# Two-layer transformer stack on eight cores: other ends and openings of the attentions, and 64-row score products in two steps of four

**Trace summary.** One profiled execution on the slowest core, in us unless ns is written; L12 is line 12 of the kernel. 1 busy time (PEld: TensorE's weight loads), 2 busy tenths in 40 slices (PEclk: granted clock), 3 DMA queues, 4 the chain that ended last, 5 costly groups with the idle time before them and its releaser, 6 DMA issues.

```text
span 321.7 us, 5584 instructions; the slowest of 8 cores (317.2 to 321.7 us)
## 1 busy us (share of the span) xinstructions
PE 267.2 (83%) x2003; PEld 205.7 (64%) x2003; DVE 192.0 (60%) x399; ACT 146.5 (46%) x287; POOL 106.5 (33%) x85
## 2 busy tenths in 40 slices
PE   0608989989799798796799977898999996978996
PEld 0208856865455575485789967685666664867896
DVE  6292654776855997401845646777888975118441
ACT  1212531366356565644314145257676756544130
POOL 5650006647872900200313000657991002003120
PEclk9999995799799999799899999999999999997999
DMA  6963002125542213000000000034200000000001
GB/s 141 282 135 87 3 1 82 28 91 124 144 138 49 55 39 88 3 2 1 0 2 0 2 0 1 2 93 109 97 3 2 3 4 1 2 0 0 19 20 39
DMA packets 11594, 15.20 MB, mean 47 GB/s; under 512 B 3168, under 2 KB 8772, under 8 KB 11568
## 3 DMA queue, kind: packets, MB, share of 16 engines
q1 hardware_dynamic: 11568, 14.85, 17.3%
HBM read 14.12 MB, written 0.59 MB: 46 GB/s over the span
## 4 chain that ended last, share of the span: by engine, by line
PE 51%; DVE 13%; issue 13%; POOL 11%; ACT 5%; DMA 4%; SPq 3%; POOLq 0%; DVEq 0%; ACTq 0%
PE ps L582 15%; PE ps L770 8%; PE ps L706 5%; PE ps L724 5%; PE ps L688 5%; POOL w_fc L1189 3%; DVE mx L1056 3%; PE ps L667 3%; PE ps L583 2%; POOL w_stage L1184 2%; PE ps L625 2%; DMA w_stage<-L_cond_b_qkv 2%; PE ps L668 2%; SPq L535 2%; DMA w_stage<-L_cond_fc_b 2%
## 5 line engine op out<-in xcount | busy, mean ns | idle before, releaser
L1056 DVE TENSOR_REDUCE mx<-ps 128x1 f32<-128x512 f32 x128 | 84.7, 685 | 31.7 <-PE ps L688 31.0
L880 ACT ACTIVATE probs<-ps 128x512 f32<-128x512 f32 x128 | 72.9, 590 | 46.4 <-PE ps L706 44.5
L706 PE MATMUL ps<-q_stack,k_stack 128*128 128x256 f32 x256 | 57.7, 311 | 3.8 <-ACT probs L880 3.2
L688 PE MATMUL ps<-k_stack,q_stack 128*128 128x512 f32 x128 | 53.9, 432 | 5.1 <-DVE mx L1056 3.7
L706 PEld LDWEIGHTS ps<-q_stack,k_stack 128*128 128x128 f32 x256 | 40.9, 192 | 19.4 <-ACT probs L880 9.1
L724 PE MATMUL ps<-probs,v_sb 128*32 128x256 f32 x512 | 36.0, 401 | 1.6 <-ACT probs L880 1.6
L770 PE MATMUL ps<-w_fc,hid 128*128 128x288 f32 x216 | 33.2, 313 | 2.2 <-DVE hid L1113 1.3
L770 PEld LDWEIGHTS ps<-w_fc,hid 128*128 128x128 f32 x216 | 31.4, 203 | 3.4 <-issue 1.4
L582 PE MATMUL ps<-hpost,w_fc 128*128 128x256 f32 x216 | 31.5, 287 | 1.6 <-DVE hpost L1024 1.6
L688 PEld LDWEIGHTS ps<-k_stack,q_stack 128*128 128x128 f32 x128 | 24.9, 196 | 10.9 <-DVE mx L1056 3.7
L582 PEld LDWEIGHTS ps<-hpost,w_fc 128*128 128x128 f32 x216 | 28.3, 191 | 3.7 <-DVE hpost L1024 2.1
(11 more groups left out here) (136 smaller groups left out, 424.8 us busy)
## 6 DMA issues: line engine op xcount, KB each, us to landing
w_stage<-L_cond_W_fc SPq DMA_DIRECT2D x4, 576.0 KB
w_stage<-L_cond_fc_w SPq DMA_DIRECT2D x4, 576.0 KB
uf<-L_cond_ada_w SPq DMA_DIRECT2D x3, 576.0 KB
probs<-L_cond_W_ada SPq DMA_DIRECT2D x2, 576.0 KB
q_stack<-hid SPq DMA_DIRECT2D x64, 2.0 KB
w_stage<-L_cond_W_qkv SPq DMA_DIRECT2D x2, 432.0 KB
residual<-x SPq DMA_DIRECT2D x2, 288.0 KB, 6.3
uf<-L_cond_W_ada SPq DMA_DIRECT2D x1, 576.0 KB
```

Source lines behind the costliest of these rows:

```text
L688: mm(ps[:, :], q_stack[:, i, p, q0:q0 + P], k_stack[:, p, :], start=True, stop=True).then_inc(done, 1)
L706: last = mm(ps[:, HALF * a:HALF * (a + 1)], k_stack[:, p, P * kt:P * (kt + 1)], q_stack[:, i, p, :], start=True, stop=True)
L880: fn(probs[:, n % 2, t % GROUP, :], ps[:, :], ACT.Exp, scale=SCALE).then_inc(free, 1)
L1056: v.tensor_reduce(mx[:, G % MX_RING, qt, 2 * pp + i:2 * pp + i + 1], ps[:, :], AX.X, ALU.max, negate=True).then_inc(free, 1)
```

**Old kernel.**

| | value |
|---|---|
| median of 3 runs | 321.92 us (321.84 to 324.41) |
| the profiled execution | 323.57 us, span 321.7 us on the slowest core (core 5) |
| spans of the cores | 317.2 to 321.7 us |
| busy, core 5: PE, weight loads, DVE | 267.2 us (83%), 205.7 us (64%), 192.0 us (60%) |
| busy, core 5: ACT, GpSimd (POOL) | 146.5 us (46%), 106.5 us (33%) |
| chain that ended last, by engine | PE 51%, DVE 13%, issue 13%, POOL 11%, ACT 5%, DMA 4% |
| mean granted TensorE clock, die 0 and die 1 | 0.984 and 0.960 |

**Computes.**

```python
H, D = 16, 18; FF = 1152; scale = 18 ** -0.5
for layer in (0, 1):
    shift_a, scale_a, gate_a, shift_m, scale_m, gate_m = split(silu(c) @ W_ada + b_ada, 6)
    h = layernorm(x) * (1 + scale_a) + shift_a          # layer 1: layernorm with w and b
    q, k, v = h @ W_qkv (+ b_qkv in layer 0)            # 16 heads of 18
    o = softmax((q * scale) @ k.T) @ v
    x = x + gate_a * (o @ W_proj + b_proj)
    h = layernorm(x) * (1 + scale_m) + shift_m
    x = x + gate_m * (gelu(h @ W_fc1 + b_fc1) @ W_fc2 + b_fc2)
```

**Change tried.** The diff has these parts. (a) In steps t with t % 4 below 2, `s1` and `s2` read only the 64 partitions of their head, instead of all 128 with zeros in the other 64. (b) At the end of an attention, two of the three gelu pieces of the first token half go to step 64, right behind the last exponent; the fourth `fc1` unit and the first `hsplit` go in between `pv`, `o_out` and `o_norm`; the last `o_out` goes from ACT to DVE; the last two `fc1` units take gelu as they are read out of PSUM; the first `fc2` products go ahead of `proj`; and the `ln` and `tr` of the second half come later. (c) At the opening, the first `mx` goes right after the ninth `s1` step with all its parts, and the q, k and v units of the second half are placed anew. (d) Two of the copies into the stacks of the second half go from DVE to ACT. (e) A small exponent on ACT in the MLP of layer 0 (`exp_set`) stands ahead of layer 1's attention. (f) The three small operations that bring the layer norm's weight and bias in go from DVE to GpSimd.

```diff
@@ -66,7 +66,7 @@
 ADA_PARTS = (((0, 1), (2, 3, 4, 5)), ((0, 1), (2, 3), (4, 5)))
 
 
-SEL_BY_ACT = ((1, 0, 1, 0, 1, 1, 0, 1), (1, 0, 1, 0, 1, 1, 0, 1))
+SEL_BY_ACT = ((1, 0, 1, 0, 1, 1, 0, 1), (1, 0, 1, 1, 1, 1, 1, 1))
 
 
 def pair_heads(unit, tile, lp):
@@ -124,7 +124,7 @@
 
 def heads_steps(layer):
 
-    steps = [("qk", layer, 0, 2), ("tr", 0, layer, 1), ("qk_out", layer, 0, 2), ("qk", layer, 0, 0), ("mod", 0, layer, 1)]
+    steps = [("qk", layer, 0, 2), ("qk", layer, 0, 0), ("tr", 0, layer, 1), ("qk_out", layer, 0, 2), ("mod", 0, layer, 1)]
     steps += sel_steps(layer, 0, 2) + [("qk_out", layer, 0, 0), ("split", 0, layer, 1), ("qk", layer, 0, 1)]
     steps += sel_steps(layer, 0, 0) + [("qk_out", layer, 0, 1), ("v", layer, 0), ("v_out", layer, 0)]
     steps += [("qk", layer, 1, 2)] + sel_steps(layer, 0, 1) + [("qk_out", layer, 1, 2), ("v", layer, 1), ("v_out", layer, 1)]
@@ -133,9 +133,9 @@
 
 def first_half_rest(layer):
 
-    at = [(-10, ("qk", layer, 1, 1)), (-9, ("qk_out", layer, 1, 1)), (-7, ("sel", layer, 1, 4)),
-          (-4, ("v", layer, 2)), (-3, ("v_out", layer, 2)), (-2, ("v", layer, 3)), (-1, ("v_out", layer, 3)),
-          (1, ("qk", layer, 1, 0)), (2, ("qk_out", layer, 1, 0))]
+    at = [(-8, ("qk", layer, 1, 1)), (-5, ("v", layer, 2)), (-4, ("v_out", layer, 2)), (-4, ("qk_out", layer, 1, 1)),
+          (-3, ("v", layer, 3)), (-2, ("v_out", layer, 3)), (1, ("sel", layer, 1, 4)),
+          (3, ("qk", layer, 1, 0)), (4, ("qk_out", layer, 1, 0))]
     return at + [(PER_GROUP * g + PER_GROUP + 1, ("sel", layer, 1, e)) for g, e in enumerate((5, 6, 7, 3))]
 
 
@@ -147,6 +147,9 @@
           (13, ("tr", 1, layer, 0)), (14, ("mod", 1, layer, 0)), (16, ("split", 1, layer, 0))]
     for u in range(EARLY_FC1):
         at += [(18 + 2 * u, ("fc1", layer, 0, u)), (19 + 2 * u, ("fc1_out", layer, 0, u))]
+    end = NS - EARLY_AT
+    at += [(end, ("gelu", layer, c)) for c in range(2)]
+    at += [(end + 3, ("fc1", layer, 0, 3)), (end + 3, ("fc1_out", layer, 0, 3)), (end + 4, ("hsplit", layer, 0, 0))]
     return [(EARLY_AT + t, step) for t, step in at]
 
 
@@ -155,13 +158,11 @@
     def fc2(tt, *chunks):
         return [("fc2", layer, tt, c) for c in chunks]
 
-    steps = []
-    for u in range(EARLY_FC1, PAIRS):
-        steps += [("fc1", layer, 0, u), ("fc1_out", layer, 0, u)]
-    steps += [("tro", layer, 1), ("tro_hi", layer, 1), ("tro_lo", layer, 1), ("gelu", layer, 0)]
-    steps += [("proj", layer, 2), ("hsplit", layer, 0, 0), ("proj", layer, 3), ("hsplit", layer, 0, 1), ("x1", layer, 2),
-              ("stats", 1, layer, 2), ("x1", layer, 3), ("stats", 1, layer, 3), ("aggr", 1, layer, 1), ("hsplit", layer, 0, 2)]
-    steps += fc2(0, 0, 1, 2) + [("ln", 1, layer, 1)] + fc2(1, 0) + [("tr", 1, layer, 1)] + fc2(1, 1, 2)
+    steps = [("fc1", layer, 0, 4), ("fc1_out", layer, 0, 4)]
+    steps += [("tro", layer, 1), ("hsplit", layer, 0, 1), ("tro_hi", layer, 1), ("tro_lo", layer, 1)]
+    steps += fc2(0, 0) + [("proj", layer, 2), ("hsplit", layer, 0, 2), ("proj", layer, 3), ("x1", layer, 2)]
+    steps += [("stats", 1, layer, 2), ("x1", layer, 3), ("stats", 1, layer, 3), ("aggr", 1, layer, 1)]
+    steps += fc2(1, 0) + fc2(0, 1) + fc2(1, 1) + [("ln", 1, layer, 1), ("tr", 1, layer, 1)] + fc2(0, 2) + fc2(1, 2)
     steps += [("mod", 1, layer, 1), ("split", 1, layer, 1)]
     more = layer < LAYERS - 1
     steps.append(("x2", layer, 0))
@@ -177,7 +178,7 @@
         if u in (1, 2, 4):
             steps.append(("hsplit", layer, 1, u // 2))
     if more:
-        steps.append(("mod", 0, layer + 1, 0))
+        steps += [("exp_set",), ("mod", 0, layer + 1, 0)]
     steps += fc2(2, 0, 1, 2) + [("x2", layer, 2)]
     if more:
         steps += [("split", 0, layer + 1, 0), ("stats", 0, layer + 1, 2)]
@@ -197,7 +198,10 @@
         s = t + AHEAD
         if s < NS:
             at[t].append(("s1", layer, s))
-            if s % PER_GROUP == PER_GROUP - 1:
+
+            if s == PER_GROUP:
+                at[t] += [(kind, layer, 0) for kind in ("mx", "mx_hi", "mx_lo", "mx_out")]
+            elif s > PER_GROUP and s % PER_GROUP == PER_GROUP - 1:
                 for off, kind in zip((2, 2, 3, 3), ("mx", "mx_hi", "mx_lo", "mx_out")):
                     at[t + off].append((kind, layer, s // PER_GROUP))
     for n in range(BLOCKS):
@@ -230,7 +234,7 @@
     [(-14, ("ada_row", 0, 1)), (-13, ("ada_t", 0, 1)), (-12, ("ada_gate", 0, 2)), (-11, ("ada_gate", 0, 5)),
      (-11, ("b2_gate", 0)), (-10, ("ada_load", 1, 0)), (12, ("ada_row", 1, 0)), (13, ("ada_t", 1, 0)), (13, ("ada_load", 1, 1)),
      (20, ("ada_row", 1, 1)), (21, ("ada_gate", 1, 2)), (22, ("ada_t", 1, 1)), (21, ("ada_load", 1, 2)), (28, ("ada_row", 1, 2)),
-     (29, ("ada_gate", 1, 5)), (30, ("ada_t", 1, 2)), (31, ("b2_gate", 1))],
+     (29, ("ada_gate", 1, 5)), (30, ("ada_t", 1, 2)), (14, ("ada_ln", 0)), (31, ("ada_ln", 1)), (31, ("b2_gate", 1))],
     [])
 
 STEPS = schedule()
@@ -342,7 +346,7 @@
         ada_rows = hf[:, :, :].rearrange("p k n -> p (k n)")[:, 0:CREP]
         mod_a = sb("mod_a", (P, LAYERS, 2, 3))
         mod_b = sb("mod_b", (P, LAYERS, 2, 3))
-        mod_t = sb("mod_t", (P, 3))
+        mod_t = sb("mod_t", (P, 2, 3))
         ln_wb = sb("ln_wb", (P, 4, 3))
         gate = sb("gate", (P, LAYERS, 2, C))
         gate_b2 = sb("gate_b2", (P, LAYERS, C))
@@ -607,6 +611,10 @@
                 for i in range(HT):
                     last = tr(ps[0:3 * TAIL, P * i:P * (i + 1)], src[:, i, 2 * P:CREP], ident[:, :])
                 last.then_inc(done, 1)
+
+            def score_rows(t, i):
+
+                return slice(SIDE * i, SIDE * (i + 1)) if t >= 0 and t % 4 < 2 else slice(0, P)
 
             pe.wait_ge(const_in, 16)
             for step in STEPS:
@@ -684,8 +692,8 @@
                         if s == 0 and layer == 0:
                             pe.wait_ge(q_zeroed, 2)
                     ps, done = bank_to_fill(pe, *step)
-                    q0 = P * qt
-                    mm(ps[:, :], q_stack[:, i, p, q0:q0 + P], k_stack[:, p, :], start=True, stop=True).then_inc(done, 1)
+                    q0, rows = P * qt, score_rows(s - AHEAD, i)
+                    mm(ps[:, :], q_stack[rows, i, p, q0:q0 + P], k_stack[rows, p, :], start=True, stop=True).then_inc(done, 1)
                 elif kind == "mx":
                     layer, g = args
                     taken_out(pe, "s1", layer, PER_GROUP * g + PER_GROUP - 1)
@@ -701,10 +709,11 @@
                         G = group_no(layer, t // PER_GROUP)
                         pe.wait_ge(mx_in[2 * (G % MX_RING) + p % 2], 32 * (G // MX_RING + 1))
                     ps, done = bank_to_fill(pe, *step)
+                    rows = score_rows(t, i)
                     for a in range(2):
                         kt = 2 * kk + a
-                        last = mm(ps[:, HALF * a:HALF * (a + 1)], k_stack[:, p, P * kt:P * (kt + 1)],
-                                  q_stack[:, i, p, :], start=True, stop=True)
+                        last = mm(ps[:, HALF * a:HALF * (a + 1)], k_stack[rows, p, P * kt:P * (kt + 1)],
+                                  q_stack[rows, i, p, :], start=True, stop=True)
                     last.then_inc(done, 1)
                 elif kind == "pv":
                     layer, n, a = args
@@ -781,6 +790,10 @@
                 if kind == "ada_c":
                     act.wait_ge(cond_in, 32)
                     fn(csil[:, 1, :], csil[:, 0, :], ACT.Exp, scale=-1.0).then_inc(cond_exp, 1)
+                elif kind == "exp_set":
+
+                    act.wait_ge(cond_step, 3)
+                    fn(csil[:, 1, :], csil[:, 0, :], ACT.Exp, scale=-1.0)
                 elif kind == "ada_row":
                     layer, part = args
                     n = 32 * len(ADA_PARTS[layer][part])
@@ -878,7 +891,7 @@
                         else:
                             taken_out(act, "ada_row", 0, 1)
                     fn(probs[:, n % 2, t % GROUP, :], ps[:, :], ACT.Exp, scale=SCALE).then_inc(free, 1)
-                elif kind == "o_out":
+                elif kind == "o_out" and args[1] != 2 * GROUPS - 1:
                     layer, g = args
                     G = 2 * GROUPS * layer + g
                     ps, free = bank_filled(act, "pv", layer, g)
@@ -904,14 +917,13 @@
                             taken_out(act, "ada_row", 1, 2)
                     ps, free = bank_filled(act, "fc1", layer, h, u)
                     size = HALF * (min(2 * u + 2, FT) - 2 * u)
-                    fn(uf[:, TOK * u:TOK * u + size], ps[:, 0:size], gelu[layer] if h else ACT.Copy).then_inc(free, 1)
-                elif kind == "gelu" and args[1] == 0:
-                    layer, h = args
-                    for u in range(PAIRS):
-                        taken_out(act, "fc1", layer, h, u)
-                    for c in range(3):
-                        part = uf[:, 3 * HALF * c:3 * HALF * (c + 1)]
-                        fn(part, part, gelu[layer]).then_inc(gelu_done, 1)
```

(36 more changed lines are left out.)

**Forecast.** TensorE was taken to set the pace in the attentions, and a chain of small operations to bound their ends. Gains of 2 + 4.4 + 2 + 0.6, about 9 us, bring 321.9 to 313 us, range 305 to 322 us.

**Effect.** New time over old: 0.9847, so faster.

The changed kernel takes 0.9847 of the time before (95% interval 0.9818 to 0.9877), 1.5% less: 0.9847 x 321.92 = 317.0 us, where 313 us was forecast with a range of 305 to 322 us. The plain medians of the 20 runs on either side, 322.52 and 323.88 us, lie closer together (0.4%), because in 15 of the 20 runs of the changed kernel one to three cores took 320 to 322 us instead of about 315, as core 1 does in the profile with stretches at the lower TensorE clock, and the ratio leaves those runs out.

A forecast was written before the change was run, and what follows sets the result against it.

The forecast's parts named there:

- the 64-row term: In both attentions: 64-row score products gain at most 7 us, shape changes take 6.5 us back; counted as 2 us gain.
- The price of a change: In the attentions: a quarter of the 0.41 us weight-load idle, twice in four steps, takes 6.5 us back.
- The gain: In the attentions: s1 of one head beside the other's s2 pair, at most 0.23 us in four steps, 32 times: 7 us.
- the clock: TensorE's clock in the whole kernel: the prediction names no cost for it.
- the rest: Everything in the change outside the 64-row score products: 7 us of gain.
- The strongest way to the other side: Attentions: nothing side by side, 0.2 us per shape change, 64 times, 12.8 against 7 us; about 328 us (slower over 1%: 0.12).
- The ends: End of each attention: gelu, hsplit and first fc2 products fill TensorE's holes, 2.2 of 3.3 us per layer, 4.4 us.
- The middle of layer 0: Opening and middle of layer 0: earlier mx, copies to ScalarE and operations to GpSimd give about 2 us.
- The early exponent table: The exponent table loaded early, counted with the opening and middle of layer 0: at most 1 us more.

**Why the prediction was right in direction and wrong in size.**

**The main cause.** The change holds two things that pull apart. The rearranged ends, the openings and the work moved off VectorE make the kernel 3.7% faster: with all score products left on 128 rows it took 311.0 us, a ratio of 0.9631 (0.9593 to 0.9669). The 64-row score products take most of that back: with them the ratio is 0.9847. Put alone into the kernel of before they made it 3.3% slower (1.033, 1.0263 to 1.0397). So the change is 1.5% faster in spite of its 64-row part, and because of the rest.

**The step that failed: the 64-row term.** The prediction set a gain of up to 7 us, from an s1 of one head running beside the s2 pair of the other, against 6.5 us for two more changes of the array's shape in every four steps, and counted 2 us of gain, where its own two numbers leave 0.5. Measured over the spans it is a loss of 7.7 us (314.4 and 306.7 us with and without it, medians of the cores). Both halves of the term were off.

- *The price of a change.* The prediction took a quarter of a weight load's idle time, 0.10 us. With all products on 128 rows TensorE needs 472 ns from one s1 to the next, with an s2 pair between them; with a change of shape it needs 662 ns, so 0.19 us more. About half of it shows in the start of the pair (320 instead of 235 ns behind the s1), and that is what the prediction priced. The other half shows inside the pair: its second product starts 223 ns behind the first instead of 118, since no weights are loaded ahead, and the first one's record is longer by as much (382 instead of 281 ns). That a change costs without any 64-row pair was shown by putting only s1 on 64 rows: four changes in four steps, and 321.0 us against 311.0.
- *The gain.* With a 64-row s1 ahead of a 64-row s2 pair of the other head, the pair started after 190 instead of 235 ns: 0.05 us, not 0.23. And the pair itself loses more than that, since the two products of a 64-row pair start 223 ns apart with or without a change. The step takes 531 ns instead of 472, so side by side it is 0.06 us slower. Nor are the engines behind always ready: in the changed kernel s2 has two banks, and the pair at 231.31 us started as the exponent that had held its bank ended (230.66 + 0.60 = 231.26 us). Four s2 products were seen to run in 0.51 us, as long as two, with all steps on 64 rows, but then the next pair waited 0.45 us for ScalarE's exponent of 0.60 us.

Added up, two changes and one step of the second kind cost TensorE 0.44 us in four steps, 14 us over 32 times (an estimate from these medians). 7.7 us of it is left in the span. Where the rest goes isn't shown, and the prices don't simply add: with every second step on 64 rows, a third change in every four steps cost under 1 us more at the upper clock. A guess is that they fall into times in which TensorE waits for exponents anyway.

**A term that was set at nothing: the clock.** The prediction has no cost for TensorE's clock. In 15 of 20 runs of the changed kernel one to three cores took 320 to 322 us instead of about 315, and the median of all 20, 322.5 us, lies just above the stated range, against 311.0 us with all products on 128 rows, where none of 8 runs (four of them with the layer-norm operations on VectorE) had such a core. In the profiled run it was core 1: its granted clock was 0.78 in the last quarter of both attentions, and it lost 3.6 us in each.

**Luck.** The forecast of 9 us against 4.3 us by the spans (318.7 to 314.4) hides two larger errors that offset each other: the 64-row term was 9.7 us too good, and the rest, counted at 7 us, was 12.0 us (318.7 to 306.7).

The Trainium skill, "TensorEngine Tiling (Array Packing)", section "Tiling Modes", says that a change of the tiling mode, as against a change of tile, drains TensorE. The traces agree, as far as an idle weight load shows it: at 543 changes between 64 and 128 rows in the changed kernel it stood idle for 0.246 us in the median, and s2's loads went from 7.2 us in 17 places without a known cause to 13.1 us in 43.

**The strongest way to the other side was half of the true mechanism.** The prediction named it: no products side by side, each change exposing 0.2 us, 64 times, 12.8 us, against 7 us from the rest, 328 us. The price per change was right (0.19 us). The loss was 7.7 us and not 12.8, and products of two heads do run side by side where nothing holds them, but without a gain. The kernel still became faster, since the rest was worth 12 us and not 7.

**The ends: right in kind, too small.** The prediction counted 2.2 us in each layer from filling TensorE's holes with gelu, fc1 and the first fc2 products. The stretch from the last exponent to the next layer's first s1 gave 4.2 us (57.1 to 52.9; up to 0.5 us of it is clock, since in the kernel before six cores were at 0.97 there, and the two at 1.00 took 56.6 and 56.7 us), and that to the kernel's end 2.9 us (39.0 to 36.1). TensorE's waits of 1.76, 0.72 and 0.86 us there became 0.87 and 0.56 us, which is 1.9 us; in layer 0 a wait of 2.1 us before the transposes of the next layer's first norm shrank as well, to at most 0.4 us, and the prediction hadn't looked there.

**The middle of layer 0: right in kind, too small.** The prediction counted 2 us for openings and middle together. At 128 rows the four quarters of layer 0's attention fell by 5.7 us (81.7 to 76.0) and the two openings by 1.3 us. With the layer-norm operations put back on VectorE, still at 128 rows, the kernel took 312.9 us instead of 311.0, so some 2 us are theirs. The prediction had seen one of them, of 1.77 us; in the kernel before there were six on a core, and on core 5 they held VectorE for 6.7 us. The rest of the 5.7 us is with the moved copies and the new places of the q, k and v units; which of them, no run tells.

**The early exponent table.** The prediction allowed it up to 1 us. The opening of layer 1 went from 11.6 to 11.2 us with everything that was changed there, and 11.0 us at 128 rows. It was not tried alone.

**What to carry to other kernels.**

In no run here did products on half of the array's rows gain: a step without any change of shape took 531 ns instead of 472, since the pair of s2 products in the same rows doesn't get its second weights ahead. Before such a change, measure one step from start to start in both shapes, price a change of shape by the whole step (0.19 us here, at most) and not by the delay of the next start alone, and look whether the engines that empty PSUM can take results faster at all. When a change bundles several things, time the bundle without each: here a 3.7% gain hid behind a 2.2% loss. Small operations on VectorE beside large ones of GpSimd can last as long as those do, so price them by their row, not by their size. And look at every core: one core at a lower clock sets the kernel's time.

**What the runs showed of the hardware.**

- A change between 64-row and 128-row products left the weight load idle for 0.246 us (median of 543 changes in the changed kernel, all cores at the upper clock). It made the step from one s1 to the next 0.19 us longer, 662 instead of 472 ns. Where only s1 was on 64 rows, the pair behind a 64-row s1 started 422 ns after it instead of 232; why it is more there, no run tells.
- A pair of 64-row products in the same 64 rows never had its second weights loaded ahead, even without a change of shape before it: 220 to 228 ns from start to start in all 120 pairs behind a 64-row s1 in the changed kernel, where 128-row pairs behind a 128-row s1 reached 118 ns.
- Products in different rows can start almost together. With all steps on 64 rows, where one 64-row s1 followed another (159 places on eight cores), 84 started 3 to 12 ns apart, 59 some 59 to 73 ns, and 16 about 277 ns.
- With the same work on 64 rows, TensorE's granted clock fell more often. With all steps on 64 rows it was near 0.79, a mixture of the two levels (1.2 and 2.4 GHz), over the last quarter of both attentions on almost all cores; with even steps on 64 rows it was 0.78 on four of eight cores in layer 0 and on two in layer 1; in the changed kernel on one core; with all on 128 rows no core was under 0.92 in those quarters. Each such fall cost a core 3.6 to 3.7 us in a quarter (23.5 or 23.6 instead of 19.9 us in the same kernel). Ahead of the falls, TensorE had worked through attention steps, busy by the profile, but with half of its rows in use in some or all of them.
- VectorE's product of two 128 x 3 tiles took 2.34 us while GpSimd worked on 128 x 1152, and both ended within 0.02 us of each other (80.46 and 80.44 us); in the kernel before the same kind of operation took 0.15 to 0.17 us where it started ahead of GpSimd's. The Trainium skill, "SBUF — State Buffer", section "Summary: rules for kernel authors", says that a VectorE operation with two SBUF inputs and a GpSimd operation that reads SBUF block each other, the later one until the earlier has ended. The trace agrees where VectorE's was the later one; in the kernel before, the 1.77 us operation was of this kind too (its end and GpSimd's are 0.02 us apart). That GpSimd is held when its operation is the later one, no row here shows.
